# The attention's batch loop written out: 128 batches in a row in each engine's program

## The chip, the cores and the metric

The kernel runs on one core of a Trainium2 chip. The metric is the device time of one execution in microseconds (us), the median of several runs. A core has five engines with a program each: PE (TensorE, the matrix engine, with its weight loads shown apart as PEld), DVE (VectorE), ACT (ScalarE), POOL (GpSimd) and SP (SyncE, which here only issues transfers). The engines meet only at semaphores.

## What is computed

Cross attention with 16 heads and a relative position bias, over 128 batches of 128 tokens by 256 features, followed by a mixture-of-experts feed-forward layer:

```python
def _L0_xattn_ref(query, key, value, Wq, bq, Wk, bk, Wv, bv, rel_emb):
    q = (query @ Wq + bq).reshape(B, Lq, H, dk).transpose(0, 2, 1, 3)
    k = (key @ Wk + bk).reshape(B, Lk, H, dk).transpose(0, 2, 1, 3)
    v = (value @ Wv + bv).reshape(B, Lk, H, dk).transpose(0, 2, 1, 3)
    scores = jnp.einsum('bhqd,bhkd->bhqk', q, k) / jnp.sqrt(jnp.float32(dk))
    scores = scores + bias[None]                  # bias = rel_emb[:, rel_idx]
    attn = jax.nn.softmax(scores, axis=-1)
    out = jnp.einsum('bhqk,bhkd->bhqd', attn, v)
    return out.transpose(0, 2, 1, 3).reshape(B, Lq, H * dk)
...
x = x + _L0_xattn_ref(_layernorm(x, axis=-1), ctx_1024, ctx_1024, ...)
x = x + _L0_ffn_ref(_layernorm(x, axis=-1), ...)
```

The feed-forward layer has a shared expert for all rows and 16 experts that each take the 128 best rows of every 1024 (router, softmax, top-k, gather, two up projections, gelu, down projection, scatter-add).

## The kernel before

The work falls into two phases. The **attention** handles one batch (128 tokens) at a time, 128 in all; the **feed-forward** handles 32 blocks of four batches for the shared expert and then 64 blocks for the 16 experts. The two overlap only at the seam.

Each engine's program of the attention is a function `body(b, s)` for batch number b and its buffer slot s, called for b from -7 to 130. It is software pipelined by hand: in one call the engines work on different batches. What they do, with the lines of the profile:

- PE: scores of batch b+1 (L446), transposes of the normalised input b+2 (L401), transposes of the probabilities of b (L470), probabilities times values of b-1 (L492), the query projection of b+2 (L410), outputs back to rows (L504), in one of four batches the router's logits (L518), value and key projections (L481, L424), and the transposes of the second norm's rows (L435).
- DVE: adds the bias to the scores and takes the row extremum, 16 heads one after the other (L773), copies half of the transposed probabilities out (L780), makes queries and keys (L743, L754), divides by the softmax sums (L785, L787), and takes mean and variance of the two layer norms (L734 with L738, L725 with L729).
- ACT: the exponentials (L627) and the other copies out of the matrix accumulator; POOL: the norms' remaining arithmetic and the high and low parts of the context; SP: loads of x seven batches ahead and of the context eight ahead, and the stores.

The helper `batches(eng, body)` calls `body`. For b from -7 to 7 and from 120 to 130 it is called with a Python number, so that each call leaves instructions of its own in the program, with constant waits and addresses. For b from 8 to 119 there is one copy of eight calls in the program, in a loop of the engine (`eng.Fori(1, B // 8 - 1)`, L67), which runs 14 times. Inside it b is a value in a register: waits compare a semaphore with a register, addresses of transfers come from registers, and instructions that compute these values stand between the others (L41, in `wait`; L47, in `count`; and at the places that use b). At the end of the eight calls the loop adds to its counter and branches back, 13 times; the 14th branch falls through. Each engine has its own loop and its own branch; there is no barrier between them. DVE's `stats_out` ends in L729, whose results only POOL reads, and the next instruction in its program is the first L773 of the next batch.

The feed-forward has loops of the same kind: L972 for the shared expert (two blocks in a round), L983 for the experts (eight blocks in a round, six rounds). The change leaves them alone.

Of the kernel before, what the change touches and what calls it, by code (L numbers as in the profile page):

```python
# [5 lines left out]
B, S, D = 128, 128, 256  # L6
# [31 lines left out]
def wait(eng, sem, n):  # L38

    if not (isinstance(n, int) and n <= 0):  # L40
        eng.wait_ge(sem, n)  # L41
# [17 lines left out]
def live(b):  # L59
    return not isinstance(b, int) or 0 <= b < B  # L60


def batches(eng, body):

    for b in range(-7, 8):
        body(b, b % 8)
    with eng.Fori(1, B // 8 - 1) as i:  # L67
        for s in range(8):
            body(8 * i + s, s)
    for b in range(B - 8, B + 3):  # L70
        body(b, b % 8)


# [5 lines left out]
def attention_phase(nc, sem, sh, x, ctx_in, wq, wk, wv, bq, bk, bv, rel, gate, x1_d, xn_d, xT_d, lg_d, shared_w):  # L79

    with ExitStack() as ctx:
# [121 lines left out]
        def pair(b, s):  # L203

            return (b - s % 2) // 2
# [5 lines left out]
        def sync(sp, steps):  # L211
            def load_x(b, s):
                wait(sp, xn_done, b - 7)
                wait(sp, xb_done, b - 7)
                sp.dma_start(xt[s % 8][:, :], x[b]).then_inc(x_ld[s % 8], 16)

            def load_ctx(b, s):
                wait(sp, clo_done, pair(b - 2, s))
                sp.dma_start(ct[s // 2 % 2][:, :, :, :],
                             ctx_in[pair(b, s)]).then_inc(c_ld[s // 2 % 2], 16)  # L220

            def load_bias(g):
                sp.dma_start(nbias[:, g, :, :], bass.AP(rel.tensor, g * GH * RELS, [[1, P], [RELS, GH], [1, S]])
                             ).then_inc(rel_ld[g], 16)

            def load_constants(b):
                if b == -6:
                    load_bias(0)
                    sp.dma_start(bv_all[:, :], bass.AP(bv.tensor, 0, [[0, P], [1, D]])).then_inc(bv_ld, 16)
                elif b == -4:  # L230
                    load_bias(1)
                    load_bias(2)
                elif b == -3:
                    load_bias(3)
                    sp.dma_start(gate_s[:, :, 0:E], gate.rearrange("(c p) n -> p c n", p=P)).then_inc(gate_ld, 16)

            def store_rows(b, s):
                sp.wait_ge(x1_done, b + 1)
                sp.dma_start(x1_d[b], x1[s % 2][:, :]).then_inc(x1_st[s % 2], 16)
                sp.wait_ge(x2_done, b + 1)  # L240
                sp.dma_start(xn_d[b], x2[s % 2][:, :]).then_inc(x2_st[s % 2], 16)

            def store_rows_T(b, s):
                sp.wait_ge(x2T_done, b + 1)
                sp.dma_start(xT_d[:, b], x2T[s % 4][:, :, :]).then_inc(x2T_st[s % 4], 16)

            def store_logits(b):

                sp.wait_ge(lg_done, b // 4 + 1 if isinstance(b, int) else (b - 3) // 4 + 1)
                sp.dma_start(lg_d[b // 4 if isinstance(b, int) else (b - 3) // 4], lg[:, :]).then_inc(lg_st, 16)  # L250

            def body(b, s):
                if isinstance(b, int) and b == -7:
                    load_x(0, 0)
                    load_ctx(0, 0)
                    load_x(1, 1)
                elif isinstance(b, int) and b == -6:
                    load_ctx(2, 2)
                elif live(b + 7):
                    load_x(b + 7, s + 7)  # L260
                if s % 2 == 0 and live(b + 8) and not (isinstance(b, int) and b < -5):
                    load_ctx(b + 8, s + 8)
                if isinstance(b, int) and b < -1:
                    load_constants(b)
                if isinstance(b, int) and b == B - 8:
                    for n in range(2):
                        for k in range(4):
                            sp.wait_ge(x2T_st[k], 16 * (n + 1))
                        sp.dma_start(sh.inp[n][:, :, :].rearrange("p b (c t) -> p b c t", c=DC), xT_d[:, 4 * n:4 * n + 4]
                                     ).then_inc(sh.x_ld[n], 16)  # L270
                if isinstance(b, int) and b == 0:
                    sp.wait_ge(wlo_done, 2)
                    for k in range(3):
                        sp.dma_start(sh.raw[k][:, :].rearrange("p (c n) -> p c n", c=DC if k < 2 else FC),
                                     shared_w[k].rearrange("(c p) n -> p c n", p=P)).then_inc(sh.loaded[k], 16)
                if isinstance(b, int) and b == B:
                    for k in range(4):
                        sp.wait_ge(x2T_st[k], 16 * 3)
                    sp.wait_ge(x1_st[0], 16 * 2)
                    sp.wait_ge(x1_st[1], 16 * 2)  # L280
                    steps.load_residual(0, 0)
                if isinstance(b, int) and b == B + 1:
                    steps.load_tokens(2, 0)
                if live(b - 2):
                    store_rows(b - 2, s - 2)
                if live(b - 3):
                    store_rows_T(b - 3, s - 3)
                if s % 4 == 3 and live(b - 4):
                    store_logits(b - 4)

            batches(sp, body)
            store_logits(B - 1)

        def gpsimd(pool):
# [66 lines left out]
            def body(b, s):  # L361
# [12 lines left out]
                else:  # L374
# [9 lines left out]
                    if live(b + 5) and not (isinstance(b, int) and b == -5):  # L384
                        ctx_lo(b + 5, s + 5)

            batches(pool, body)

        def tensor(pe, steps):
            pe.wait_ge(sh.ident_made, 1)  # L390

            def raise_clock():
                for n in range(10):
                    pe.matmul(s_ps[0][:, n % GH, :], ident[:, :], ident[:, :], start=True, stop=True)
# [188 lines left out]
                pe.wait_ge(att_done, B)  # L583

            raise_clock()
            batches(pe, body)

        def scalar(act, steps):
            act.dma_start(wk_in, wk.rearrange("(c p) n -> p c n", p=P)).then_inc(wk_ld, 16)
# [54 lines left out]
            def weights_hi(hi, src, ld):  # L644
                act.wait_ge(ld, 16)
                act.activation(hi, src, ACT.Copy).then_inc(whi_done, 1)
# [71 lines left out]
            act.wait_ge(v1_made, 5)  # L718
            first_ctx_hi()
            weights_hi(wk_hi, wk_in, wk_ld)  # L720
            batches(act, body)

        def vector(dve, steps):
            def stats(src, b, s, st, mv, var, done):
# [161 lines left out]
                steps.product(1, 3)  # L886
                steps.hidden_lo(1, 1, 3)

            batches(dve, body)

        engines = Steps()
        engines.sync, engines.gpsimd, engines.tensor = sync, gpsimd, tensor
        engines.scalar, engines.vector = scalar, vector
        return engines

# [743 lines left out]
```

## Time and profile before

| | |
|---|---|
| median of 3 runs | 2801.4 us (2800.83 to 2804.31) |
| profiled execution: device time | 2805.65 us |
| profiled execution: span, first to last instruction | 2803.9 us |
| PE busy | 2706.1 us, 97% |
| DVE busy | 1844.3 us, 66% |
| ACT busy | 1541.5 us, 55% |
| POOL busy | 1472.1 us, 53% |
| mean granted clock of PE | 0.979 of full speed |

The shares are means over the span. In the page's table of 40 slices (70 us each) DVE stands at seven tenths or more in the first 16 slices, which are the attention, and at three to seven tenths after that; PE stands at nine in nearly all. The clock line shows tenths of full speed, where 9 stands for anything from 0.9 up. PE has two speeds, 1.2 and 2.4 GHz; a granted clock between 0.5 and 1.00 is a mean over a stretch with both.

### The profile page before, as it was taken

The page shows a single profiled execution, that of the slowest core. Times are in us where ns is not written, and L with a number is a line of the kernel's source. Part 1 is how long each engine was busy: PE and PEld are TensorE (multiplying, and loading weights), DVE is VectorE, ACT ScalarE, POOL GpSimd, SP SyncE. Part 2 cuts the span into 40 slices and gives each one's busy share as a digit, 9 for nine tenths or more (in the row PEclk, how much of TensorE's full clock was granted, in tenths as well). Part 3 has the DMA queues.
Part 4 walks back from the last instruction along what each step waited for, and adds up shares of the span by engine and source line. Part 5 has one row for each costly group of instructions (what it writes and reads, how often), then busy time and mean ns, then how long its engine had stood idle before and what let it go on. Part 6 is the DMA issues. An engine that isn't in the chain of part 4 may idle for free.

```text
span 2803.9 us, 68360 instructions
## 1 busy us (share of the span) xinstructions
PE 2706.1 (97%) x22036; PEld 2356.9 (84%) x22036; DVE 1844.3 (66%) x6795; ACT 1541.5 (55%) x3853; POOL 1472.1 (53%) x1561
## 2 busy tenths in 40 slices
PE   8999999999999999999999999999999999999998
PEld 7877777777777778888888888888888888888887
DVE  7988888888888889667444445555555555555553
ACT  6888888888888889443333333333333333333333
POOL 5766666666666666100000016566666666666664
PEclk8999999999999999999999999999999999999999
DMA  3222222222222222432222324444444444444433
GB/s 120 85 80 79 80 79 78 80 78 77 80 79 80 79 80 79 138 105 99 91 90 91 104 90 88 82 83 83 83 83 83 84 83 84 83 83 83 84 61 43
DMA packets 197436, 237.76 MB, mean 85 GB/s; under 512 B 20976, under 2 KB 167792, under 8 KB 196976
## 3 DMA queue, kind: packets, MB, share of 16 engines
q1 hardware_dynamic: 146848, 165.35, 18.9%
q0 software_dynamic: 49152, 67.14, 14.8%
q8 instruction: 215, 3.52, 0.5%
q14 instruction: 117, 0.96, 0.1%
q10 hardware_dynamic: 1104, 0.79, 0.1%
HBM read 130.44 MB, written 102.76 MB: 83 GB/s over the span
## 4 chain that ended last, share of the span: by engine, by line
PE 68%; DVE 17%; issue 10%; ACT 3%; DVEq 0%; POOL 0%; ACTq 0%; DMA 0%; SPq 0%; POOLq 0%
PE bank L1140 37%; PE high L1161 19%; DVE sc L773 7%; ACT pr L627 3%; DVE qk L754 3%; PE low L1125 2%; PE high L470 2%; DVE nmax L773 2%; PE high L481 1%; PE low L492 1%; PE low L410 1%; PE bank L446 1%; DVE qk L743 1%; DVE pT L780 1%; DVE st L725 1%
## 5 line engine op out<-in xcount | busy, mean ns | idle before, releaser
L627 ACT ACTIVATE pr<-sc,nmax 128x128 f32<-128x128 f32 x2048 | 650.5, 395 | 0.0
L1140 PE MATMUL bank<-xhi,whi 128*128 128x512 f32 x1536 | 605.4, 394 | 0.5 <-issue 0.2
L1140 PE MATMUL bank<-xhi,wlo 128*128 128x512 f32 x1536 | 598.3, 390 | 0.0
L1140 PE MATMUL bank<-xlo,whi 128*128 128x512 f32 x1536 | 597.9, 389 | 0.0
L1084 POOL DMA_INDIRECT out<-yo,idx x256 | 422.5, 1651 | 305.9 <-DVE yo L1439 207.2
L1064 POOL DMA_INDIRECT inp<-normed_rows,idx x256 | 278.8, 1089 | 428.5 <-DVE xlo L1400 315.0
L773 DVE CUSTOM_DVE_ANT_0 sc<-bank,nbias 128x128 f32<-128x128 f32 x2048 | 461.6, 286 | 52.0 <-PE bank L446 45.2
L1250 ACT ACTIVATE nbias<-bank 128x512 f32<-128x512 f32 x384 | 229.0, 596 | 441.0 <-PE bank L1140 440.9
L1421 DVE TENSOR_TENSOR hlo<-nbias,hhi 128x512 fp32r<-128x512 f32 x384 | 266.0, 693 | 270.9 <-ACT hhi L1256 270.9
L1256 ACT ACTIVATE hhi<-nbias 128x512 fp32r<-128x512 f32 x384 | 242.9, 633 | 361.5 <-DVE nbias L1414 361.4
L1161 PE MATMUL high<-whi,hlo 128*128 128x256 f32 x1520 | 430.1, 283 | 0.0
L1161 PE MATMUL high<-wlo,hhi 128*128 128x256 f32 x1520 | 430.1, 283 | 0.0
L1161 PE MATMUL high<-whi,hhi 128*128 128x256 f32 x1520 | 429.7, 283 | 0.0
L1414 DVE TENSOR_TENSOR nbias<-bank,nbias 128x512 f32<-128x512 f32 x384 | 264.7, 689 | 206.3 <-ACT nbias L1250 205.8
L1140 PEld LDWEIGHTS bank<-xhi,wlo 128*128 128x128 f32 x1536 | 288.3, 188 | 61.3
L1140 PEld LDWEIGHTS bank<-xhi,whi 128*128 128x128 f32 x1536 | 288.6, 188 | 59.0 <-issue 2.4
L1140 PEld LDWEIGHTS bank<-xlo,whi 128*128 128x128 f32 x1536 | 288.8, 188 | 56.4
L470 PE MATMUL high<-ident,pr 128*128 128x128 f32 x2048 | 311.4, 284 | 10.5 <-issue 7.8
L1161 PEld LDWEIGHTS high<-whi,hhi 128*128 128x128 f32 x1520 | 291.4, 192 | 3.8
L1161 PEld LDWEIGHTS high<-wlo,hhi 128*128 128x128 f32 x1520 | 291.4, 192 | 3.7
L1161 PEld LDWEIGHTS high<-whi,hlo 128*128 128x128 f32 x1520 | 291.4, 192 | 0.0
L470 PEld LDWEIGHTS high<-ident,pr 128*128 128x128 f32 x2048 | 238.2, 145 | 29.8 <-issue 11.3
(122 smaller groups left out, 4492.4 us busy)
## 6 DMA issues: line engine op xcount, KB each, us to landing
xt<-in_x SPq DMA_DIRECT2D x128, 128.0 KB, 2.1
ct<-in_ctx SPq DMA_DIRECT2D x64, 256.0 KB, 2.8
x_rows<-x SPq DMA_DIRECT2D x128, 128.0 KB, 2.6
normed_rows<-x SPq DMA_DIRECT2D x128, 128.0 KB, 2.1
normed_rows_transposed<-x2T SPq DMA_DIRECT2D x128, 128.0 KB, 1.9
inp<-normed_rows_transposed SPq DMA_DIRECT2D x32, 512.0 KB, 5.2
res<-x_rows SPq DMA_DIRECT2D x32, 512.0 KB, 4.7
out<-yo SPq DMA_DIRECT2D x32, 512.0 KB, 3.4
```

What stands on the lines that cost most here:

```text
L470: last = pe.transpose(ring[g % 2][:, j, :], pr[s % 2][:, g, j, :], ident[:, :])
L627: act.activation(pr[s % 2][:, g, j, :], sc[s % 2][:, g, j, :], ACT.Exp, bias=nmax[s % 2][:, g, j:j + 1], scale=-1.0).then_inc(exp_done[g], 1)
L754: last = dve.tensor_scalar(part_slots(h, s, m, 1 + j), k_ps, parity[:, j:j + 1], bk_par[:, j, m:m + 1], ALU.mult, ALU.add)
L773: dve.tensor_tensor_reduce(out=sc[s % 2][:, g, j, :], in0=s_ps[g][:, j, :], in1=nbias[:, g, j, :], scale=1.0, scalar=-LOWEST, op0=ALU.add, ...
L1064: pool.indirect_dma_start(out=inp[q % 2][:, r, :], out_offset=None, in_=xn_rows, in_offset=bass.IndirectOffsetOnAxis(ap=idx_e[es][:, q * R ...
L1084: pool.indirect_dma_start(out=out_rows, in_=yo[q % 2][:, r, :], in_offset=None, out_offset=bass.IndirectOffsetOnAxis(ap=idx_e[es][:, q * R ...
L1140: last = pe.matmul(bank[:, :], w[k][ws][:, c * F + f * P:c * F + (f + 1) * P], x[s][:, c, :], start=m == 0, stop=m == len(parts) - 1)
L1161: last = pe.matmul(acc, h[s][:, f, r * P:(r + 1) * P], w[2][ws][:, f * D:(f + 1) * D], start=m == 0, stop=m == len(parts) - 1)
L1250: act.activation(act_g[f % 2], g_ps[f % 2][:, :], ACT.Gelu).then_inc(gelu_done, 1)
L1256: act.activation(hhi[s][:, f, :], hid[f % 2], ACT.Copy).then_inc(hhi_done, 1)
L1414: dve.tensor_tensor(hid[f % 2], u_ps[f % 2][:, :], act_g[f % 2], ALU.mult).then_inc(hid_done, 1)
L1421: dve.tensor_tensor(hlo[s][:, f, :], hid[f % 2], hhi[s][:, f, :].bitcast(fp32), ALU.subtract).then_inc(hlo_done, 1)
```

## The change

The loop in `batches` goes away. `body` is called for every b from -7 to 130 with a Python number, on each of the five engines, so that all 128 batches stand in the programs one after the other, with constants in place of registers. The order of the work on each engine, the waits between engines, the buffers and the transfers stay the same.

```diff
-def batches(eng, body):
-
-    for b in range(-7, 8):
-        body(b, b % 8)
-    with eng.Fori(1, B // 8 - 1) as i:
-        for s in range(8):
-            body(8 * i + s, s)
-    for b in range(B - 8, B + 3):
+def batches(body):
+
+    for b in range(-7, B + 3):
         body(b, b % 8)
...
-            batches(sp, body)
+            batches(body)
...
-            batches(pool, body)
+            batches(body)
...
-            batches(pe, body)
+            batches(body)
...
-            batches(act, body)
+            batches(body)
...
-            batches(dve, body)
+            batches(body)
```

Lines behind the helper move up by five, so that L446 before is L441 after, L729 is L724 and L773 is L768.

PE, the bottom of the loop before: the last transposes of the eighth call, the loop's counter and branch, and then what follows after the last round.

```order
L435 MATMUL low<-ident,x 128x128 x2
L470 MATMUL high<-ident,pr 128x128 x4
L67 REGISTER_ALU
L67 COMPARE_AND_BRANCH
L446 MATMUL bank<-qk 128x256 x8
```

PE, the top of the loop before, to which that branch goes back (the unconditional branch enters the loop the first time).

```order
L67 UNCONDITIONAL_BRANCH
L67 ISA
L41 ISA
L446 MATMUL bank<-qk 128x256 x8
L397 REGISTER_ALU
L41 REGISTER_ALU
L401 MATMUL low<-ident,xn 128x128 x2
```

PE after, at the same place, the seam between batches 15 and 16: the scores follow the transposes with nothing in between.

```order
L465 MATMUL high<-ident,pr 128x128 x4
L430 MATMUL low<-ident,x 128x128 x2
L465 MATMUL high<-ident,pr 128x128 x4
L441 MATMUL bank<-qk 128x256 x8
L396 MATMUL low<-ident,xn 128x128 x2
L465 MATMUL high<-ident,pr 128x128 x8
L487 MATMUL low<-pT,v 32x128 x16
```

The matmuls between two seams are the same; no row of L67 is left in the program.

DVE before, inside the loop, from the keys of one batch to the first score instruction of the next (an ISA row here is L732's register instruction or, on L773, the score instruction and the read of its accumulator).

```order
L754 TENSOR_SCALAR qk<-low,parity,bk_par 128x2x128 x2
L732 ISA
L734 BN_STATS st<-xt 128x6
L47 REGISTER_ALU
L738 BN_AGGR mv<-st 128x2
L780 COPY pT<-high 128x512
L725 BN_STATS st<-x 128x6
L729 BN_AGGR mv<-st 128x2
L47 REGISTER_ALU
L773 ISA sc,nmax<-bank,nbias 128x128
L773 ISA nmax 128x1
```

DVE after, the same stretch.

```order
L749 TENSOR_SCALAR qk<-low,parity,bk_par 128x2x128 x2
L729 BN_STATS st<-xt 128x6
L733 BN_AGGR mv<-st 128x2
L775 COPY pT<-high 128x512
L720 BN_STATS st<-x 128x6
L724 BN_AGGR mv<-st 128x2
L768 ISA sc,nmax<-bank,nbias 128x128
L768 ISA nmax 128x1
```

The register instructions are gone, two of L47 in each batch among them; the order of the rest is the same.

## Rows read from the trace of the kernel before

**Rows 1.** The page: engines' busy time; PE clock by slices; instruction queues.

```profile
PE 2706.1 (97%) x22036; PEld 2356.9 (84%) x22036; DVE 1844.3 (66%) x6795; ACT 1541.5 (55%) x3853; POOL 1472.1 (53%) x1561
...
PEclk8999999999999999999999999999999999999999
...
q8 instruction: 215, 3.52, 0.5%
q14 instruction: 117, 0.96, 0.1%
```

**Rows 2.** Windows by stretch: length, each engine's busy us, granted clock, DMA.

```profile
85.42:149.44 64.02, 62.45 (x769) 52.87 (x769) 60.91 (x345) 57.09 (x179) 47.69 (x64) 1.00 0.27 80
149.44:1063.05 913.61, 848.28 (x9986) 714.31 (x9985) 796.89 (x4473) 745.95 (x2315) 620.10 (x832) 0.95 0.26 79
117.36:149.44 32.08, 31.32 (x385) 26.44 (x385) 30.56 (x173) 28.58 (x90) 23.83 (x32) 1.00 0.30 90
1063.05:1094.92 31.87, 31.32 (x387) 26.48 (x386) 30.37 (x173) 28.58 (x91) 23.84 (x32) 1.00 0.32 101
...
1117.37:2803.90 1686.53, 1670.64 (x9931) 1483.00 (x9930) 865.75 (x1323) 632.76 (x1040) 715.75 (x544) 1.00 0.39 87
```

**Rows 3.** Instructions of L67, the loop: min/median/max ns, first and last start.

```profile
L67 SPq COMPARE_BRANCH  x14: 40/45/50, 155.2 to 1069.0; - x14
...
L67 PEldq COMPARE_BRANCH  x14: 83/3614/4413, 156.3 to 1069.9; - x14
...
L67 ACTq COMPARE_BRANCH  x14: 40/45/54, 156.9 to 1070.5; - x14
...
L67 DVEq COMPARE_BRANCH  x14: 60/68/68, 158.9 to 1072.4; - x14
...
L67 POOLq COMPARE_BRANCH  x14: 44/48/54, 160.2 to 1073.8; - x14
```

**Rows 4.** Timeline of PE at one seam: start us, us, what, idle before.

```profile
296.88 0.60 PE L470 MATMUL high<-ident,pr 128*128 128x128 f32 x4
...
300.62 2.09 PE L446 MATMUL bank<-qk 32*128 32x256 f32 x16 [3.14 <-issue]
...
311.01 1.15 PE L446 MATMUL bank<-qk 32*128 32x256 f32 x16 [0.16 <-DVE qk L754]
```

**Rows 5.** Waits in 149.44:1063.05: total us, times, longest us.

```profile
PE bank L446 <- issue: 41.9, 13, 3.9
...
PE bank L446 <- DVE qk L754: 7.4, 26, 0.4
...
DVE sc L773 <- PE bank L446: 43.4, 13, 4.3
DVE qk L743 <- PE low L410: 21.8, 13, 2.3
```

**Rows 6.** Waits in 85.42:149.44, the loop's first round.

```profile
PE bank L446 <- DVE qk L754: 0.8, 2, 0.4
DVE qk L754 <- PE low L424: 0.6, 2, 0.3
...
PE high L504 <- DVE pT L780: 0.5, 2, 0.3
```

**Rows 7.** Timeline of DVE, in the loop (first two) and behind it.

```profile
118.86 0.18 DVE L729 BATCH_NORM_AGGREGATE mv<-st 128x2 f32<-128x6 f32 x1
119.10 0.29 DVE L773 CUSTOM_DVE_ANT_0 sc<-bank,nbias 128x128 f32<-128x128 f32 x1
...
1080.34 0.18 DVE L729 BATCH_NORM_AGGREGATE mv<-st 128x2 f32<-128x6 f32 x1
1080.51 0.29 DVE L773 CUSTOM_DVE_ANT_0 sc<-bank,nbias 128x128 f32<-128x128 f32 x1
```

**Rows 8.** The chain that ended last, by time, in the first round: start, us.

```profile
102.14 0.43 DVE st L725
102.91 0.29 DVE sc L773
```

**Rows 9.** The experts' loop: its branch; PE's timeline there; the window behind it.

```profile
L983 PEldq COMPARE_BRANCH  x6: 83/3710/3764, 1938.7 to 2641.7; - x6
...
1942.43 0.39 PE L1140 MATMUL bank<-xhi,wlo 128*128 128x512 f32 x1
1942.96 0.49 PE L1140 MATMUL bank<-xhi,whi 128*128 128x512 f32 x1
...
1942.90:1960.00 17.10, 17.04 (x102) 15.22 (x103) 8.59 (x12) 6.50 (x11) 11.18 (x8) 1.00 0.44 92
```

## Prediction

> **What bounds the kernel now.** I read the page first, then windows by stretch, then the loop's own instructions, then the waits around them. The page says PE 97% busy over the span [rows 1], which hides two stages. The feed-forward, behind 1117 us, is untouched by the change, and its time is carried over whole. The attention is the part to read.
>
> There the windows tell three things [rows 2]. The loop's first round of eight batches, measured from one batch's scores on PE to those eight batches later (85.42 to 149.44), took 64.02 us. The scores run one batch ahead, so the first backward branch falls behind that window. The following 104 batches hold 13 backward branches and took 913.61 us, which is 70.28 us for eight: 6.26 us more in each round. In the first window the clock is 1.00, in the long one 0.95.
>
> The second reading is what bounds a round when no branch disturbs it. In the 64.02 us PE is busy 62.45 and DVE 60.91 [rows 2]. Neither is bare: PE waits twice for DVE's keys and twice for DVE's copies, DVE twice for PE [rows 6], all between 0.3 and 0.4 us. The chain of work runs along DVE there [rows 8], with short detours over PE. So a quiet round is bounded by DVE's own instruction stream, with PE close behind.
>
> The third is the seam. All five engines branch, but only PE pays: median 3614 ns, against 45 to 68 ns on the other four [rows 3]. (The minimum, 83 ns, is the 14th branch, which falls through.) In the timeline PE ends its transposes at 297.48 and starts the scores at 300.62: 3.14 us with nothing to wait for that the profile shows. Then 16 score matmuls take 2.09 us where the same 16 take 1.15 at 311.01 [rows 4]: PE is at its lower speed behind the stall. Over the 13 rounds the stall is 41.9 us of idle PE, and DVE waits 43.4 us for the scores at the same 13 places, then 21.8 us more for the queries that the slowed PE makes [rows 5]. DVE, the bound of a quiet round, thus loses time at each seam and has no slack to win it back.
>
> The Trainium skill ("Runtime: NRT & Kernel Launch", Instruction fetch mechanics) says that instructions are prefetched strictly in sequence and that a taken branch to a target outside the buffered window must fetch it first; the 3.6 us on PE agrees with that. The skill ("Advanced Engine Details and Errata", Control Flow Timing) also gives about 108 ns for a compare and branch; by that price 13 branches would be worth an estimated 1.4 us, and the change would end near 2794 us. The row for PE is 33 times that, so the measurement decides and this case gets no chance.
>
> **The change part by part.**
>
> *The seam on PE.* The change takes away 13 taken branches. What a seam costs in all is read from the two windows rather than added up: 913.61 - 13 x 64.02 = **81.35 us**. It splits into idle and speed. PE's idle is 913.61 - 848.28 = 65.33 us against 13 x (64.02 - 62.45) = 20.41, so 44.9 us more, which is the 41.9 us of stall and some waits behind it [rows 2, 5]. PE's busy time is 848.28 against 13 x 62.45 = 811.85, so 36.4 us more for the same matmuls at the lower speed (9986 records against 13 x 769 = 9997). Together 81.3. I take the whole away: with no stall nothing drops the clock, since the quiet round held 1.00 from end to end. What is late next is DVE, as in the first round.
>
> *The 45 to 68 ns branches of the other engines.* DVE's lies in a wait for PE that lasts longer (43.4 us over 13 seams, 3.3 each). They are inside the 81.35 and are not counted again.
>
> *Register instructions.* In the loop they stand between others on all engines. Most run while the engine behind them is still busy and cost nothing. One place shows: on DVE, L729 ends at 119.04 and the next score instruction starts at 119.10, a gap of 0.06 us; in the straight code behind the loop the same two overlap by 0.01 [rows 7]. That is some 0.07 to 0.08 us a batch, and it lies on the chain [rows 8]. The change removes it from 112 batches: at most 112 x 0.075 = 8.4 us. The lower bound is nothing, if a wait on PE grows by as much; below nothing is excluded, as no instruction is added. The nearest row with both effects is the straight code behind the loop: four batches took 31.87 us there and 32.08 in the loop with no seam, at 31.32 us of busy PE in both [rows 2]. Over 28 groups of four, 28 x 0.21 = **5.9 us**. I take this value, since it is a measured period and not a sum of gaps.
>
> *Constant addresses for SP's transfers.* SP's issues shrink by their register instructions. SP loads x seven batches ahead, which is 56 us at 8 us a batch, so nobody waits for this: 0 us.
>
> *Instruction traffic.* The loop's code is fetched again in each round already: the larger queue moved 215 packets over the run [rows 1]. Straight code needs about as many. PE alone has 22036 matmuls and as many weight loads, 64% of all instructions, so I take this queue for PE's. No term.
>
> Sum: 81.35 + 5.9 = 87.25, say 87 us. Against the profiled execution 2805.65 - 87 = 2718.65. The median of the runs is 4.25 us under the profiled execution, and I carry the difference over: 2801.4 - 87 = **2714 us**.
>
> **The rivals.**
>
> *A. The seam goes, but the clock still drops.* If PE's lower speed came from the attention's mix of short matmuls and not from the stall, only the idle would go: 44.9 + 5.9 = 51 us, **2750 us**. For it: the experts' loop has the same branch, 3710 ns, and yet the clock stays at 1.00 there [rows 9], so a long branch by itself does not drop it. Against it: in that loop PE went on through the branch on queued matmuls, with 0.14 us between the last of them (ended 1942.82) and the next (1942.96) [rows 9]; so the engine hardly stood still. In the attention it stands still for 3 us each time, and the two windows without a stall show 1.00 [rows 2]. I give it 4%.
>
> *B. The straight code runs into its own fetches, and the kernel becomes slower.* This is one mechanism at one place: PE's program in the attention becomes one long stream, every piece of it used once. Price: 215 packets for 44072 matmuls and loads is one packet for about 205; the 112 batches have 2 x 96 x 112 = 21500 of them (769 matmuls for eight batches), so about 105 packets. A packet takes 0.5% of 16 x 2803.9 us / 215 = 1.04 us. If PE stood still for each, 105 x 1.04 = 109 us come against the 87: **2823 us**. It decides for slower from 87 / 105 = 0.83 us of uncovered time a packet. Against it: the quiet round, which is straight code from its first to its last instruction, passed about 7.5 packets' worth with 1.57 us of idle PE in all, of which 1.3 are waits for DVE [rows 2, 6]; so at most 0.04 us a packet is uncovered. 3%.
>
> *C. DVE's remaining waits go as well.* With DVE faster by 0.3 us in four batches the waits for PE might fall in the shadow of something else. Then a round is DVE's busy time and its small fixed gaps: 64.02 - 0.6 (waits for PE) - 8 x 0.075 = 62.8, so 64.02 + 913.61 - 14 x 62.8 = 98 us, **2703 us**. Against it: those waits sit in the batches with logits, whose matmuls stay. 6%.
>
> *D. The register gap moves into a wait.* 81.35 alone: 2720 us. It lies inside the forecast's own range, which is 2708 to 2723.
>
> That the loop would still be in the program can be excluded: the order of the changed program has no row of L67.
>
> **How the numbers follow.** Forecast 87% (2714 us, with D), A 4%, B 3%, C 6%. The cost of a seam follows the length of the stall, and that need not be the same in a run without the profiler: one branch took 4.4 us against the median of 3.6 [rows 3]. I allow half of that difference, 0.4 us, for each of 13 seams, which is 5 us to either side. The range 2702 to 2728 takes in the forecast, C and that spread, and leaves A and B out. About 0.2%, 5.6 us, is what a measurement of this kernel can tell from no change. Faster by more than that: 96% (forecast, A, C); within: 1%; slower: 3% (B).
>
> **What would show it.** Right: no long PE wait "issue" before the scores; granted clock 1.00 through the attention from 100 us on; eight batches in 63.6 to 64.0 us throughout; L724 directly followed by L768 on DVE without a gap in every batch; the experts' stage as long as before (1686.5 us from 1117.37 on [rows 2]). Wrong: a stall of PE that returns at regular distances with no branch (B); a clock of 0.95 in the attention although PE has no gap over 1 us (A); or a round above 64.2 us in which DVE waits for PE or POOL at new places, which would say that the quiet round was not yet the settled state, since it was at most 16 batches long in the trace of before.

## The result

The changed kernel took **2715.5 us** (median of 4 runs, 2713.2 to 2716.3); the kernel before, with its profiled execution among the runs, 2802.9 us. The ratio is 0.9686, with a 95% interval of 0.9670 to 0.9703. The forecast was 2714 us. The profiled execution has a span of 2713.9 us against 2803.9.

The page of the changed kernel: busy time, clock by slices, instruction queues, as in [rows 1].

```profile
PE 2668.2 (98%) x22036; PEld 2331.5 (86%) x22036; DVE 1840.1 (68%) x6795; ACT 1532.8 (56%) x3853; POOL 1472.6 (54%) x1561
...
PEclk8999999999999999999999999999999999999999
...
q8 instruction: 181, 2.97, 0.5%
q14 instruction: 125, 1.02, 0.1%
```

The instruction counts of the engines are those of before. PE is busy 37.9 us less for the same matmuls: that is the clock. The larger instruction queue carries 181 packets in place of 215.

Windows of the changed kernel, cut at the same batches as the first three and the last of [rows 2].

```profile
85.00:148.53 63.53, 62.36 (x769) 52.99 (x768) 60.90 (x345) 56.77 (x180) 47.57 (x64) 1.00 0.28 81
148.53:973.98 825.45, 810.97 (x9986) 688.77 (x9985) 791.81 (x4473) 738.21 (x2316) 618.52 (x832) 1.00 0.30 87
116.75:148.53 31.78, 31.18 (x385) 26.48 (x384) 30.50 (x173) 28.41 (x91) 23.79 (x32) 1.00 0.30 87
1028.27:2713.90 1685.63, 1670.29 (x9931) 1482.98 (x9930) 865.79 (x1323) 632.35 (x1040) 718.13 (x544) 1.00 0.40 87
```

The 104 batches that held the 13 seams went from 913.61 to 825.45 us, 88.2 less. That is 63.50 us for eight, as long as the first round, with a clock of 1.00 throughout. PE idles 14.5 us there in place of 65.3 and is busy 37.3 us less. The first round became 0.5 us shorter, and the stretch behind the attention kept its length to 0.9 us.

Waits of the changed kernel in 148.53:973.98 (PE's and DVE's), which answer to [rows 5].

```profile
PE bank L441 <- issue: 9.6, 26, 0.4
PE high L499 <- DVE pT L775: 2.3, 12, 0.2
...
DVE qk L749 <- PE low L419: 8.2, 26, 0.3
```

The long waits are gone, on PE (41.9 us) and on DVE (43.4 and 21.8 us). What remains are waits of 0.2 to 0.4 us between the two. The 26 that the profile calls "issue" are waits for DVE too: each ends 0.10 us after DVE has finished the keys, here at 290.98 and 291.08.

```profile
289.99 0.99 DVE L749 TENSOR_SCALAR qk<-low,parity,bk_par 128x256 f32<-128x256 f32 x2
...
291.08 1.15 PE L441 MATMUL bank<-qk 32*128 32x256 f32 x16 [0.36 <-issue]
```

On DVE the gap of [rows 7] is closed, here in the timeline (start us, us):

```profile
117.72 0.42 DVE L720 BATCH_NORM_STATS2 st<-x 128x6 f32<-128x256 f32 x1
118.24 0.18 DVE L724 BATCH_NORM_AGGREGATE mv<-st 128x2 f32<-128x6 f32 x1
118.41 0.29 DVE L768 CUSTOM_DVE_ANT_0 sc<-bank,nbias 128x128 f32<-128x128 f32 x1
```

### The profile page after: what moved, and what is told of

It is laid out like the page before. It is cut to its first block, busy times and chain, and to the rows that moved or that the text cites. A ratio compares the mean times of both kernels' runs of the same rounds, so it can differ in the third digit from the quotient of the medians.

```text
span 2713.9 us, 65653 instructions
## 1 busy us (share of the span) xinstructions
PE 2668.2 (98%) x22036; PEld 2331.5 (86%) x22036; DVE 1840.1 (68%) x6795; ACT 1532.8 (56%) x3853; POOL 1472.6 (54%) x1561
## 4 chain that ended last, share of the span: by engine, by line
PE 80%; DVE 9%; issue 5%; ACT 2%; POOL 2%; DMA 0%; DVEq 0%; POOLq 0%; ACTq 0%; SPq 0%
PE bank L1135 39%; PE high L1156 20%; PE high L465 4%; DVE sc L768 3%; PE low L405 3%; PE bank L441 2%; PE high L476 2%; PE low L487 2%; PE low L1120 2%; ACT pr L622 2%; PE low L419 2%; DVE qk L749 2%; PE high L499 2%; PE low L396 1%; DVE st L720 1%
## 5 line engine op out<-in xcount | busy, mean ns | idle before, releaser
L768 DVE CUSTOM_DVE_ANT_0 sc<-bank,nbias 128x128 f32<-128x128 f32 x2048 | 461.4, 285 | 2.7 <-PE bank L441 1.8
L465 PE MATMUL high<-ident,pr 128*128 128x128 f32 x2048 | 294.5, 277 | 3.0 <-ACT pr L622 1.0
L465 PEld LDWEIGHTS high<-ident,pr 128*128 128x128 f32 x2048 | 228.5, 141 | 17.2 <-issue 7.8
```

What stands on the lines that cost most here:

```text
L465: last = pe.transpose(ring[g % 2][:, j, :], pr[s % 2][:, g, j, :], ident[:, :])
L768: dve.tensor_tensor_reduce(out=sc[s % 2][:, g, j, :], in0=s_ps[g][:, j, :], in1=nbias[:, g, j, :], scale=1.0, scalar=-LOWEST, op0=ALU.add, ...
```

## The experiments

The time agreed with the forecast; whether for its reasons had to be tried. The first runs were to show whose branch costs what. All times are medians, compared with the kernel before on the same chip (2799 to 2803 us).

**The mark.** The changed kernel again, beside the next three.

> The changed kernel once more, as the mark beside the other three on the same chip: 2713 to 2717 us.

It took 2713.5 us, ratio 0.9695 (0.9680 to 0.9710).

**PE's program alone written out.** `batches` got a flag for each engine:

```diff
-def batches(eng, body):
+def batches(eng, body, straight=False):
+    if straight:
+        for b in range(-7, B + 3):
+            body(b, b % 8)
+        return
...
-            batches(pe, body)
+            batches(pe, body, True)
```

> Only PE's program is written out; DVE, ACT, POOL and SP keep the loop. Theory (the seam is PE's own branch): the 81 us of the seams go, the register gap on DVE stays, 112 batches x 0.075 us = 8.4 us above the changed kernel: 2722 to 2726 us. Rival (any engine's backward branch holds the others up at the seam): a good part of the 81 us stays, 2740 us or more.

It took **2773.0 us**, ratio 0.9907 (0.9892 to 0.9922), some 50 us above the theory and in the rival's range. PE's branch is gone, and yet two thirds of the gain are missing. Waits in 147.04:1030.47:

```profile
PE high L508 <- DVE pT L784: 43.5, 32, 3.3
...
DVE sc L777 <- issue: 39.7, 13, 3.3
```

DVE stands still 13 times, 3.05 us on average, with nothing to wait for that the profile shows, and PE then waits for DVE. The timeline of DVE at one of these places:

```profile
292.74 0.18 DVE L733 BATCH_NORM_AGGREGATE mv<-st 128x2 f32<-128x6 f32 x1
296.01 0.29 DVE L777 CUSTOM_DVE_ANT_0 sc<-bank,nbias 128x128 f32<-128x128 f32 x1 [3.09 <-issue]
```

This is DVE's loop seam. Its branch is recorded there with 68 ns, as before [rows 3]; the lost time stands behind the branch, not in it. In the kernel before, the same gap is filled with a wait for PE's late scores, which ended at about the same moment, so the profile put it down to PE.

The trace of the kernel before had it all the same, in the loop's own instructions (window 150:300). Behind each branch the loop's next register instruction starts 0.3 us after the branch began on ACT (as on SP and POOL), and 3.1 us after it on DVE.

```profile
L67 ACTq COMPARE_BRANCH  x3: 45/45/54, 156.9 to 297.2; - x3
L67 ACTq FUSED_REGOPS  x3: 50/50/50, 157.2 to 297.5; - x3
...
L67 DVEq COMPARE_BRANCH  x3: 68/68/68, 158.9 to 299.3; - x3
...
L67 DVEq FUSED_REGOPS  x2: 74/78/81, 162.0 to 231.8; - x2
```

**All but DVE written out.** The same flag on the other four engines.

> All programs are written out except DVE's, which keeps the loop. If the register gap on DVE is the whole remainder, the time is that of the kernel with only PE written out, 2722 to 2726 us. If the remainder belongs to the register instructions of ACT, POOL or PE, it stays with the changed kernel at 2713 to 2717 us.

It took 2775.4 us, ratio 0.9912 (0.9896 to 0.9927), outside both expectations and as long as the run with only PE written out: DVE's loop alone accounts for that run's remainder. The waits repeat the picture (window 149.00:1034.73).

```profile
PE high L508 <- DVE pT L784: 51.0, 51, 3.4
...
DVE sc L777 <- issue: 40.2, 13, 3.3
```

**All but PE written out.**

> All programs are written out except PE's, which keeps the loop. Theory (the seam is PE's): 13 seams stay. The register gap on DVE is gone in the quiet batches, worth 0 to 8 us: 2794 to 2803 us. Rival (the other engines' branches cause a good part): 2780 us or less.

It took 2786.7 us, ratio 0.9960 (0.9933 to 0.9986), between the two expectations. From the windows of these runs the price of one seam, a round with it less the same kernel's first round, is:

| whose loop stays | long window, us, over 13 | first round, us | a seam, us |
|---|---|---|---|
| all (before) | 913.61, 70.28 | 64.02 | 6.26 |
| PE's only | 896.91, 68.99 | 63.60 | 5.39 |
| DVE's only | 885.73, 68.13 | 64.18 | 3.95 |
| DVE's, ACT's, POOL's, SP's | 883.43, 67.96 | 64.15 | 3.81 |

The rows of the two windows, first of the kernel in which only PE loops, then of the one in which only DVE does:

```profile
148.43:1045.34 896.91, 840.11 (x9986) 709.55 (x9985) 795.05 (x4473) 741.76 (x2316) 618.58 (x832) 0.96 0.27 81
...
149.00:1034.73 885.73, 828.55 (x9986) 707.07 (x9985) 795.52 (x4473) 739.16 (x2316) 618.45 (x832) 0.98 0.28 82
```

The prices do not add up to the whole, 5.39 + 3.95 against 6.26, because the two stalls lie side by side: whoever takes away one uncovers the other. The first rounds, which hold no seam, show whose the register term is: 64.02 to 64.18 us where DVE loops, 63.60 where only PE does, and 63.47 where only ACT, POOL and SP do (83.77:147.24 in the run that follows).

**PE and DVE written out, the rest in loops.** The theory formed from this was tried on its own.

> PE's and DVE's programs are written out; ACT, POOL and SP keep the loop. New theory after the runs with one engine's loop: PE and DVE each stand still for some 3 us behind their own branch, at the same time, so that either alone is nearly as bad as both; ACT, POOL and SP do not stand still, and their register instructions cost nothing. Then the whole gain is here: 2713 to 2717 us. If the other three engines' loops cost something too, the time lies above 2720 us.

It took 2713.6 us, ratio 0.9684 (0.9670 to 0.9697): the whole gain. The loops of ACT, POOL and SP cost nothing that can be measured.

**Half as many seams.** 16 batches in a round on every engine:

```diff
-    with eng.Fori(1, B // 8 - 1) as i:
-        for s in range(8):
-            body(8 * i + s, s)
+    with eng.Fori(0, 7) as i:
+        for s in range(16):
+            body(16 * i + 8 + s, s % 8)
```

> The loop of before with 16 batches in a round on every engine, 7 rounds and 6 taken branches in place of 13. Theory (a fixed price for each taken branch, 6.26 us): 7 x 6.26 = 44 us less than before, 2757 to 2761 us. Rival (the price grows with the length of the body, for instance because all of it is fetched anew before PE goes on): half the branches at twice the price, near 2803 us.

It took 2754.9 us, ratio 0.9838 (0.9821 to 0.9856): 44.0 us less than the kernel before on that chip (2798.9) for 7 seams fewer, 6.29 each (5.8 to 7.2 by the interval). A body of twice the length does not raise the price.

This run shows something more. The experts' loop (L983) was not edited, and its round is the same 832 matmuls, yet PE's taken branches there, 3.7 us before [rows 9], now take 0.21:

```profile
L983 PEldq COMPARE_BRANCH  x6: 76/213/216, 1890.2 to 2591.6; - x6
...
q8 instruction: 149, 2.44, 0.4%
```

What changed with it is the instruction queue q8, which is PE's (the second line is from the page). In one round of that loop, from branch to branch, q8 moved nine packets in the kernel before (1938.69:2079.41) and none here (1890.25:2030.51). So it is not the length of the body alone that decides: the branch is dear where the loop's instructions are fetched again in each round, and cheap where they are not. Why the same loop is fetched in one program and not in the other was not tried; its place in the program is what moved.

**Short branches.** On the changed kernel, a tiny loop where the seams were, first on PE, then (with `dve.Fori` and a wait on `v1_made`) on DVE:

```diff
+                if b % 8 == 0 and 16 <= b < B - 7:
+                    with pe.Fori(0, 2):
+                        pe.wait_ge(sh.ident_made, 1)
                 if live(b + 1):
                     scores(b + 1, s + 1)
```

> The changed kernel with a tiny loop on PE at the 13 places of the old seams: two rounds around a wait that has long been met, so one taken backward branch each, to an instruction just before it. Theory (it is the way back over a long body that costs): 13 x 0.2 to 0.8 us, 2717 to 2726 us. Rival (a taken branch of PE costs its 3.6 us anyway, with the lower clock behind it): 13 x 6.26 = 81 us more, 2796 us.

> The changed kernel with a tiny loop on DVE at the 13 places of the old seams, one taken backward branch each to an instruction just before it. Theory (DVE too stands still only on the way back over its long body): DVE is the bound, so each costs the few register and branch instructions, 0.2 to 0.5 us, 3 to 7 us in all: 2717 to 2722 us. Rival (any taken branch of DVE stops it for 3 us): 13 x 3.1 = 40 us or more, 2755 us or above.

The condition holds at 14 places, one more than the expectations say. On PE it took 2715.0 us, ratio 0.9692 (0.9676 to 0.9709), no different from the changed kernel and just under the theory's range; on DVE 2721.9 us, ratio 0.9721 (0.9704 to 0.9738), 6.4 us more than the changed kernel's 2715.5. The branches themselves, of PE in the one and of DVE in the other (x28: each is taken once and falls through once; min/median/max ns):

```profile
L523 PEldq COMPARE_BRANCH  x28: 76/142/362, 155.6 to 981.5; - x28
...
L824 DVEq COMPARE_BRANCH  x28: 50/53/68, 154.4 to 988.0; - x28
```

The longest of PE is 0.36 us where the branch back over eight batches took 3.6. On DVE, which is the bound, each tiny loop costs about half a microsecond, for its register, branch and wait instructions, and not 3: 6.4 us over 14 by the medians, and 7.95 over 13 by the 104 batches of the trace, which take 833.40 us (144.86:978.26) in place of 825.45. A taken branch as such is cheap on both; what costs is the way back to instructions that must be fetched again. The Trainium skill ("Runtime: NRT & Kernel Launch", Instruction fetch mechanics) gives this as a fetch of the branch's target when it lies outside the buffered instructions; these runs agree with that, by the packets of q8 in the run above and in the next one.

**A covered branch.** The kernel before, with 16 idle matmuls in front of PE's branch:

```diff
+                if not isinstance(b, int) and s == 7:
+                    pe.wait_ge(x2T_done, b - 1)
+                    pe.wait_ge(qT_done, b + 3)
+                    for n in range(16):
+                        pe.matmul(sh.low[:, 0, :], wk_hi[:, 0, 0:P], sh.hi[2][0][:, 0:2 * D], start=True, stop=True)
```

> The kernel before, with the loop, and 16 matmuls of 128x512 in PE's program in front of the branch; their result is overwritten unread. They take 16 x 0.227 = 3.6 us a round, 51 us over 14 rounds. Theory (the clock falls because PE stands still during the branch, and queued work hides the branch): the seams' 81 us go and 51 to 56 us come, 2773 to 2778 us, with a granted clock of 1.00 in the loop. Rival (the branch also holds up queued matmuls, or the clock falls for another reason): up to 81 us stay, 2800 to 2855 us, with the clock at 0.95.

It took 2796.1 us, ratio 0.9983 (0.9974 to 0.9993). The clock did as the theory said and the time did not. The branch, the window over 13 rounds (and 1.3 us behind them) and PE's timeline at one seam:

```profile
L67 PEldq COMPARE_BRANCH  x14: 83/3582/3884, 157.4 to 1059.6; - x14
...
149.51:1053.00 903.49, 867.89 (x10211) 728.13 (x10211) 798.05 (x4476) 747.55 (x2319) 619.26 (x834) 1.00 0.26 81
...
295.85 3.92 PE L556 MATMUL low<-whi 128*128 128x512 f32 x16
300.07 1.15 PE L446 MATMUL bank<-qk 32*128 32x256 f32 x16 [0.30 <-issue]
...
301.42 0.27 PE L470 MATMUL high<-ident,pr 128*128 128x128 f32 x1
303.11 0.93 PE L470 MATMUL high<-ident,pr 128*128 128x128 f32 x7 [1.42 <-issue]
```

The branch takes 3.58 us as ever, PE idles only 0.30 us at it, and the score matmuls take 1.15 us, not 2.09 [rows 4]: the clock stays at 1.00 in the row of the window (at one of the 13 seams it still fell: 0.51 in 579.90:583.30). So the lower clock came from PE standing still, not from the branch. Two things spoil the time. The 16 matmuls take 3.92 us in place of 3.6, and PE stops once more, 1.42 us in the middle of a group of transposes in which only the first has a wait; over 13 rounds that is 16.1 us in the row of waits below (window 149.51:1056). It is not new: the kernel before has 7.8 us of it, at 7 of its 13 seams. And the scores come as late for DVE as before, which waits for them and can only hide its own stall in that.

```profile
PE high L470 <- issue: 16.1, 13, 1.6
...
DVE sc L778 <- PE bank L446: 47.3, 13, 4.0
```

The second stop is, by its instruction packets, the next piece of the program arriving late. At each of the 13 seams q8 moves one packet during the branch and a second one right behind it; PE goes on 1.25 to 1.55 us after each of them has landed, the first time with the end of the branch, the second time with the end of the stop. At the seam shown they run from 297.38 to 298.31 and from 300.92 to 301.85; the rows are for 296.01:299.69, which is the branch, and 299.70:303.11.

```profile
q8 instruction: 1, 0.02, 1.6%
...
q8 instruction: 1, 0.02, 1.7%
```

**The experts' loop.** The same branch, where matmuls of 0.23 us are queued:

```diff
-        for e in range(2):
...
-        with eng.Fori(1, E // 2 - 1) as i:
...
-        for e in range(E - 2, E):
+        for e in range(E):
             for q in range(Q):
                 body(SH + Q * e + q, e, e % 2, q)
```

> The changed kernel with the experts' loop written out too, which removes five taken branches of PE of about 3.5 us each. Theory (there the branch runs while matmuls are queued, so PE hardly stands still): at most 5 x 0.14 us, no measurable change, 2713 to 2717 us. Rival (each such branch is lost time on PE): 5 x 3.5 = 17 us less, 2698 us.

It took 2713.4 us, ratio 0.9693 (0.9678 to 0.9709), against 2713.5 for the changed kernel beside it. Five branches of 3.5 us under queued work cost nothing.

**A faster kernel.** With the seams gone DVE is the bound of the attention, and its two remaining gaps, 0.10 us each, lie between a statistics instruction and the aggregation that reads it. On the changed kernel, the first aggregation was moved (`means_in` is the second half of `stats_in`):

```diff
-            def stats(src, b, s, st, mv, var, done):
+            def stats(src, b, s, st, mv, var, done, between=None):
                 dve.bn_stats(st[s % 2][:, :], src[:, :]).then_inc(var, 1)
+                if between is not None:
+                    between()
...
                 if live(b - 1):
-                    stats_out(b - 1, s - 1)
+                    stats_out(b - 1, s - 1, (lambda: means_in(b + 5, s + 5)) if live(b + 5) else None)
```

> The changed kernel with one step moved on DVE: the aggregation of the first norm's statistics goes behind the second norm's statistics, so that neither aggregation follows directly on the instruction whose result it needs. If DVE bounds a straight round, its two gaps of 0.10 us a batch go and the time falls by up to 128 x 0.2 = 26 us, to 2690 to 2700 us. If PE is the bound once DVE has no seam, nothing moves: 2713 to 2717 us.

It took **2687.6 us**, ratio 0.9592 (0.9578 to 0.9605), 27.9 us under the changed kernel, faster than both, and 2.4 us beyond the expected range. One round of it, and DVE's timeline:

```profile
143.17:204.98 61.81, 61.58 (x769) 52.87 (x768) 60.19 (x345) 56.82 (x180) 47.54 (x64) 1.00 0.30 90
...
205.70 0.42 DVE L720 BATCH_NORM_STATS2 st<-x 128x6 f32<-128x256 f32 x1
206.03 0.17 DVE L737 BATCH_NORM_AGGREGATE mv<-st 128x2 f32<-128x6 f32 x1
206.22 0.18 DVE L726 BATCH_NORM_AGGREGATE mv<-st 128x2 f32<-128x6 f32 x1
```

A round falls from 63.50 to 61.81 us, 1.69, which over 16 rounds of eight is 27 us. PE is now busy for all but 0.23 us of it and waits for nobody in the long window; DVE has become the one that waits (13.8 us in 26 waits for PE, against 8.2). This confirms the forecast's reading that DVE bounds a quiet round; with this step PE has become the bound.

## Why the forecast came out

- **The bound of a quiet round** was right: DVE, with PE close behind, shown by the last experiment.
- **The seams, 81.35 us, as the difference of two windows** was right in size. The first round, which has no seam, became 0.49 us shorter; 13 times that is 6.4 of the 88.2 us, which leaves 81.8 for the seams. The term was read from whole rounds and not added up from causes, and so it was safe against the mistake in the next point. Idle and clock split as forecast: 50.9 and 37.3 us came off PE's idle and busy time, with the register term in the first, against 44.9 and 36.4.
- **"Only PE pays" was wrong.** The step read the branch's own record, 45 to 68 ns on DVE [rows 3], and took DVE's wait at the seam for a wait on PE [rows 5]. DVE has a stall of its own of some 3 us behind its branch, covered by PE's. For this change it made no difference, since both loops go at once; the right number does not bear this step out. A forecast of writing out PE's program alone, made by the same step, missed by 50 us.
- **The register term** was mis-sized: 5.9 us taken, some 7 measured (14 rounds at 0.49 us are 6.9; 88.16 - 81.35 + 0.49 from the first round is 7.3). A round of 63.50 us is therefore just under the 63.6 to 64.0 that was to show the forecast right. It came from the four batches behind the loop, two of whose four gaps were still open, and was scaled as if all were closed; the upper bound, 8.4, was nearer.
- **Rival A** (the clock drops without a stall) fell: 1.00 throughout, and 1.00 too where the branch was covered. **Rival B** (fetches of straight code uncovered) did not happen: in 104 batches PE's waits "issue" sum to 9.6 us, none is above 0.4 us, and all are waits for DVE's keys. **Rival C** did not happen by itself: DVE still waits for PE in the batches with logits, 8.2 us in 26 waits.
- **Instruction traffic**: the forecast said about as many packets; they are 34 fewer. The queue is PE's: it shows 181 packets in each run in which PE's attention is written out and the experts' loop is kept, 169 with that loop written out too, 215 where PE keeps the loop of eight, and 149 with rounds of 16. The loop of eight fetched nine packets in every round.
- The four microseconds between the profiled execution and the median were carried over whole; the median of the changed kernel's other three runs, 2714.8, lies 1.4 us under its profiled 2716.2 us. The forecast was 1.5 us low.
- Rival D's "own range", 2708 to 2723, is worked out nowhere; the range of the forecast is 2702 to 2728.

## What to carry to other kernels

When a seam costs, price the whole round with it against one without it before you look for the culprit: stalls of several engines can lie side by side, the profile names the last, and removing only that one uncovers the next. A loop's branch is harmless where its engine has enough queued work behind it (the experts' loop) or where the loop's next instruction follows it at once (ACT, POOL, SP, 0.3 us), so it was enough here to write out the programs of the two engines that stand still. To find them, look on each engine for the time from the branch to the loop's next instruction, and in the instruction queues for packets that come again in every round. Once nothing else stops the bounding engine, its smallest gaps, 0.1 us a batch here, are worth an edit.

## What the runs showed of the hardware

- The time lost behind a taken branch stands in the branch's record on PE (3.6 us) but not on DVE, where the record says 68 ns and the next instruction starts 3.1 us after the one before the branch ended. Who reads only the records of branches finds one of the two.
- A taken branch was dear where the loop's instructions were fetched again. On PE it took 0.1 to 0.4 us over one instruction, 0.21 over the shared expert's loop (192 matmuls a round, no packet of q8), 3.6 over eight batches (768 matmuls, nine packets a round) and 3.5 over sixteen (15 packets a round). The experts' loop (832 matmuls) had both: 3.7 us with nine packets a round, 0.21 with none.
- On the other engines the gap behind the branch goes up between the bodies that were run: 0.2 us on ACT over 179 instructions a round, 2.4 to 2.8 us on ACT in the run with rounds of 16, some 3 us on DVE over 345 (counting instructions that the engine itself carries out); 0.2 us on POOL (64). Which length is held, and what the place in the program does to it, was not tried.
- PE's clock fell where PE stood still for 3 us between short matmuls, also where it did so waiting for DVE with no branch in its program (clock 0.98 over the long window of the kernel with only PE written out), and at 12 of 13 seams it did not fall where queued matmuls ran through a branch of the same length.
